# Graph attention in buckets of 128 edges, and router one-hots turned by TensorE

### What is the reference?

```python
def gt_layer(edge_index, embeds, qT, kT, vT, ln_s, ln_b):     # twice
    rows, cols = (edge_index[0], edge_index[1])
    ...
    att = jnp.clip(jnp.einsum('ehd,ehd->eh', q, k), -10.0, 10.0)
    expAtt = jnp.exp(att)
    attNorm = jax.ops.segment_sum(expAtt, rows, num_segments=n)[rows]
    att = expAtt / (attNorm + 1e-08)
    res = (att[..., None] * v).reshape(-1, d)
    agg = jax.ops.segment_sum(res, rows, num_segments=n)
    ...
# the router
    e = jax.nn.leaky_relu(a_src[src] + a_dst[dst], negative_slope=0.2)
    e_max = jax.ops.segment_max(e, dst, num_segments=M)
    ee = jnp.exp(e - e_max[dst])
    denom = jax.ops.segment_sum(ee, dst, num_segments=M)
    alpha = ee / (denom[dst] + 1e-16)
    msg = h[src] * alpha[:, :, None]
    agg = jax.ops.segment_sum(msg, dst, num_segments=M)...
```

### What does the change do?

Five things are changed. The graph of attention rounds its buckets to 128 edges instead of 256, so that each edge tile has a node tile of its own: 1620 edge tiles, 405 steps a layer; its list of owners has 1620 entries. In attention each tile's product has its own PSUM region and its own addition: four additions a step instead of two, the first two of them placed ahead of the weighing, and TensorE signals after every two tiles. The router sum's node one-hots are no longer compared out by VectorE: TensorE transposes the other one-hots into PSUM, and ScalarE copies them to six buffers instead of four. The order of VectorE's work in both loops changes accordingly. The scratch for DMA descriptors is halved to 8192 bytes a partition.

```diff
-    def __init__(self, nc, name, key, other, edges, parts, nodes):
+    def __init__(self, nc, name, key, other, edges, parts, nodes, pair):
...
-        self.room = RUN - 1 + PAIR * LANES - 1
-        bound = (edges + self.tiles * self.room) // (PAIR * LANES)
-        self.pairs = bound + bound % 2
-        self.edge_tiles = PAIR * self.pairs
+        self.pair = pair
+        self.room = RUN - 1 + pair * LANES - 1
+        bound = (edges + self.tiles * self.room) // (pair * LANES)
+        self.edge_tiles = GROUP * -(-bound * pair // GROUP)
+        self.pairs = self.edge_tiles // pair
...
@@ attend @@
-        per = GROUP // PAIR
+        per = GROUP
...
-                wait(pe, m["added"], 2 * (k - 2) + 2)
-                for p in range(GROUP // PAIR):
-                    for e in range(PAIR):
-                        ins = pe.matmul(ps_sum[j % 2][0:NODE_TILE, p * 256:p * 256 + SUMS],
-                                        hot[:, j, PAIR * p + e, :], vals[:, j % 2, PAIR * p + e, :],
-                                        start=e == 0, stop=e == PAIR - 1)
-                ins.then_inc(m["summed"], 1)
+                for h in range(2):
+                    wait(pe, m["added"], per * (k - 1) + 2 * h + 2)
+                    for i in range(2):
+                        ins = pe.matmul(ps_sum[h][0:NODE_TILE, i * 256:i * 256 + SUMS], hot[:, j, 2 * h + i, :],
+                                        vals[:, j % 2, 2 * h + i, :], start=True, stop=True)
+                    ins.then_inc(m["summed"], 1)
...
-            def add_sums(k, r, j):
-                dve.wait_ge(m["summed"], k + 1)
-                for p in range(per):
-                    a = at(acc, numbers.of(k * per + p))
-                    wait(dve, m["added"], 2 * k + p)
-                    dve.tensor_tensor(a, a, ps_sum[j % 2][0:NODE_TILE, p * 256:p * 256 + SUMS], ALU.add)\
+            def add_tile(e):
+                def add(k, r, j):
+                    a = at(acc, numbers.of(k * per + e))
+                    dve.wait_ge(m["summed"], 2 * k + e // 2 + 1)
+                    wait(dve, m["added"], per * k + e)
+                    dve.tensor_tensor(a, a, ps_sum[e // 2][0:NODE_TILE, e % 2 * 256:e % 2 * 256 + SUMS], ALU.add)\
                         .then_inc(m["added"], 1)
-                numbers.load((k + 1) * per)
-            edge_steps(dve, total, [(0, dots), (2, near_hot), (0, sum_dots), (-1, weigh), (1, one_hot), (0, clip),
-                                    (-2, add_sums)], lambda n: side.vector(dve, n), side.last)
+                    if e == per - 1:
+                        numbers.load((k + 1) * per)
+                return add
+            edge_steps(dve, total, [(0, dots), (2, near_hot), (-2, add_tile(0)), (0, sum_dots), (-2, add_tile(1)),
+                                    (-1, weigh), (-2, add_tile(2)), (1, one_hot), (0, clip), (-2, add_tile(3))], lambda n: side.vector(dve, n), side.last)
...
@@ neighbour_sum @@
+            def turn(k, r, j):
+                pe.wait_ge(m["near_hots"], k + 1)
+                wait(pe, m["one_hots"], k - 1)
+                for e in range(WIDE):
+                    ins = pe.transpose(ps_hot[j % 2][:, e, 0:NODE_TILE], hot_t[:, j % 2, e * LANES:(e + 1) * LANES],
+                                       c.ident16[0:NODE_TILE, 0:NODE_TILE])
+                ins.then_inc(m["turned"], 1)
...
-            steps(pe, [(1, load_tiles), (-5, add_up), (1, fetch)])
+            steps(pe, [(1, load_tiles), (-5, add_up), (1, fetch), (1, turn)])
...
+            def one_hot(k, r, j):
+                act.wait_ge(m["turned"], k + 1)
+                wait(act, m["summed"], (k - HOTS) + 1)
+                act.copy(hot[:, k % HOTS], ps_hot[j % 2][:, :, 0:NODE_TILE]).then_inc(m["one_hots"], 1)
+            steps(act, [(-3, high), (-4, middle), (-1, exps), (0, one_hot)])
...
-            def one_hot(k, r, j):
-                wait(dve, m["summed"], (k - 4) + 1)
-                dve.tensor_tensor(hot[:, k % 4], node_no[:], g.loc[:, bass.ds(k * WIDE, WIDE)].unsqueeze(2)
-                                  .broadcast_to([LANES, WIDE, NODE_TILE]), ALU.is_equal).then_inc(m["one_hots"], 1)
-
...
             steps(dve, [(0, gather_info), (-6, add_sum(0)), (-1, leaky), (-6, add_sum(1)), (2, near_hot), (-6, add_sum(2)),
-                        (-2, one_hot), (-6, add_sum(3)), (-6, load_tiles)])
+                        (-6, add_sum(3)), (-6, load_tiles)])
...
-        gnn = Graph(nc, "gnn", ins["src"], ins["dst"], 200000, NODE_TILE, 6250)
+        gnn = Graph(nc, "gnn", ins["src"], ins["dst"], 200000, NODE_TILE, 6250, 1)
...
-        gat = Graph(nc, "gat", ei[1], ei[0], 131072, NODE_TILE, 6250)
+        gat = Graph(nc, "gat", ei[1], ei[0], 131072, NODE_TILE, 6250, PAIR)
...
-    nc = bacc.Bacc("TRN2", target_bir_lowering=False, num_devices=1)
+    nc = bacc.Bacc("TRN2", target_bir_lowering=False, num_devices=1, dynamic_dma_scratch_size=8192)
```

More of the change, by code:

```diff
@@ L342, in _ @@
             dve.tensor_scalar(rows_i[:], rows_i[:], 4, None, ALU.arith_shift_right)
-            chain(dve.tensor_scalar(tiles_i[:], tiles_i[:], 8, None, ALU.arith_shift_right))
+            chain(dve.tensor_scalar(tiles_i[:], tiles_i[:], 6 + g.pair, None, ALU.arith_shift_right))
             dve.tensor_copy(rows_f[:], rows_i[:])
@@ L356, in _ @@
             dve.tensor_copy(base16[:, 1, :], base_i[:].rearrange("m b w -> m (b w)")).then_inc(m["digits_out"], 1)
-            chain(dve.scalar_tensor_tensor(out=dest[:, 0:BUCKETS], in0=tile0[:, 0:BUCKETS], scalar=float(PAIR * LANES),
+            chain(dve.scalar_tensor_tensor(out=dest[:, 0:BUCKETS], in0=tile0[:, 0:BUCKETS], scalar=float(g.pair * LANES),
                                            in1=sums(2), op0=ALU.mult, op1=ALU.add))
@@ L389, in _ @@
                 .then_inc(m["dest_ready"], 1)
-            owners = ps_b[0:1].rearrange("o (a x) -> o a x", a=2)[:, :, 0:g.pairs // 2]
-            dve.tensor_scalar(tiles_sb[:].rearrange("o (a x) -> o a x", a=2), owners, float(g.tiles - 1), None,
-                              ALU.min).then_inc(m["tile_ready"], 1)
+            for h, ps in enumerate((ps_a, ps_b)):
+                owners = ps[0:1].rearrange("o (a x) -> o a x", a=2)[:, :, 0:g.pairs // 4]
+                last = dve.tensor_scalar(tiles_sb[:, h * (g.pairs // 2):(h + 1) * (g.pairs // 2)]
+                                         .rearrange("o (a x) -> o a x", a=2), owners, float(g.tiles - 1), None, ALU.min)
+            last.then_inc(m["tile_ready"], 1)
             for i in range(blocks + 3):
@@ L468, in _ @@
                               start=True, stop=True)
[L469 to L472, removed]
+            for a in range(4):
+                part, ps = g.pairs // 4, (ps_a, ps_b)[a // 2]
+                ins = pe.matmul(ps[0:1, a % 2 * 512:a % 2 * 512 + part], s.ones16[0:BUCKETS, :],
+                                past_tile[:, a * part:(a + 1) * part], start=True, stop=True)
             ins.then_inc(m["dests"], 1)
@@ L760, in fetch_q @@
                 wait(pe, m["prods"], k - 1)
-                for p in range(per):
[L762 to L765, removed]
+                for e in range(per):
+                    ins = pe.matmul(ps_q[j % 2][:, e * D:(e + 1) * D], hot_t[:, j % 2, e * LANES:(e + 1) * LANES],
+                                    at(qs, numbers.of(k * per + e)), start=True, stop=True)
                 ins.then_inc(m["q_ready"], 1)
@@ L788, in exps @@
                 act.activation(weights, scores, ACT.Exp).then_inc(m["exps"], 1)
-                wait(act, m["summed"], k - 1)
+                wait(act, m["summed"], 2 * (k - 1))
                 act.activation(vals[:, j % 2, :, D:SUMS], scores, ACT.Exp).then_inc(m["exps_out"], 1)
@@ L809, in one_hot @@
                     dve.wait_ge(m["node_nos"], 1)
-                wait(dve, m["summed"], (k - SLOTS) + 1)
+                wait(dve, m["summed"], 2 * ((k - SLOTS) + 1))
                 dve.tensor_tensor(hot[:, j], over(node_no, GROUP), own_tile(g, k), ALU.is_equal)\
@@ L827, in weigh @@
                 dve.wait_ge(m["exps"], k + 1)
-                wait(dve, m["summed"], k - 1)
+                wait(dve, m["summed"], 2 * (k - 1))
                 dve.tensor_tensor(vals[:, j % 2, :, 0:D].rearrange("p e (h d) -> p e h d", d=HEAD),
@@ L838, in clip @@
                     .then_inc(m["clips"], 1)
-            def add_sums(k, r, j):
-                dve.wait_ge(m["summed"], k + 1)
-                for p in range(per):
-                    a = at(acc, numbers.of(k * per + p))
-                    wait(dve, m["added"], 2 * k + p)
-                    dve.tensor_tensor(a, a, ps_sum[j % 2][0:NODE_TILE, p * 256:p * 256 + SUMS], ALU.add)\
-                        .then_inc(m["added"], 1)
-                numbers.load((k + 1) * per)
-            edge_steps(dve, total, [(0, dots), (2, near_hot), (0, sum_dots), (-1, weigh), (1, one_hot), (0, clip),
-                                    (-2, add_sums)], lambda n: side.vector(dve, n), side.last)
```

(26 more changed lines are left out.)

### What does the profiler show before the change?

The page is one execution under the profiler, slowest core; times in us unless marked ns, Lnnn a source line. Parts: engine busy times, 40 slices in busy tenths (PEclk is TensorE's granted clock), DMA queues, the critical chain, the costliest instruction groups (busy, mean ns, idle before and its releaser), DMA issues. The chain is left out here.

```text
span 9086.3 us, 105073 instructions
## 1 busy us (share of the span) xinstructions
PE 5324.7 (59%) x27325; PEld 4227.5 (47%) x27325; DVE 5841.4 (64%) x15899; ACT 1129.0 (12%) x4107; POOL 4962.2 (55%) x5420
## 2 busy tenths in 40 slices
PE   6979555455444554455555555555557777777541
PEld 3646344444444444344444444445435555555341
DVE  8988455555555555666666666666755555555797
ACT  0000200000000000200000000000222222222231
POOL 2424166666666666355555656555335555555793
PEclk6555877777777777777777777777658888887655
DMA  1000443334343333333333333333332222222336
GB/s 28 4 7 5 111 109 108 108 106 109 110 110 107 110 109 106 90 102 102 103 104 102 104 102 105 103 102 102 107 56 48 50 47 48 46 51 47 84 103 168
DMA packets 504021, 777.10 MB, mean 86 GB/s; under 512 B 121545, under 2 KB 364222, under 8 KB 503442
## 3 DMA queue, kind: packets, MB, share of 16 engines
q0 software_dynamic: 202656, 454.22, 19.3%
q1 hardware_dynamic: 292838, 304.95, 13.0%
q10 hardware_dynamic: 7948, 11.21, 0.5%
HBM read 698.60 MB, written 71.36 MB: 85 GB/s over the span
## 5 line engine op out<-in xcount | busy, mean ns | idle before, releaser
L700 POOL DMA_INDIRECT att_kv_e<-kv,gnn_idx x3336 | 3170.5, 950 | 2272.7 <-DVE att_vals L829 1102.7
L777 PE MATMUL att_ps_sum<-att_vals,att_hot 128*125 128x136 f32 x6672 | 1397.4, 370 | 2381.6 <-DVE att_vals L829 1924.8
L777 PEld LDWEIGHTS att_ps_sum<-att_vals,att_hot 128*125 128x125 f32 x6672 | 1201.0, 258 | 2581.4 <-DVE att_vals L829 2062.8
L700 POOL DMA_INDIRECT max_rows<-rows,gat_idx x1128 | 1064.7, 944 | 946.5 <-ACT src_sb L1841 430.4
L802 DVE TENSOR_TENSOR att_prod<-att_ps_q,att_kv_e 128x512 f32<-128x512 f32 x834 | 570.2, 684 | 1352.8 <-remote 786.7
L764 PE MATMUL att_ps_q<-qs,att_hot_t 125*128 x6672 | 1188.0, 333 | 103.5 <-issue 75.6
L764 PEld LDWEIGHTS att_ps_q<-qs,att_hot_t 125*128 125x128 f32 x6672 | 1124.1, 251 | 116.0 <-issue 115.5
L1863 DVE CUSTOM_DVE_ANT_0 max_junk<-max_far,max_ps_b 125x256 bf16<-125x256 bf16 x2256 | 800.4, 417 | 480.4 <-PE max_ps_b L1827 237.7
L845 DVE TENSOR_TENSOR acc<-acc,att_ps_sum 125x136 f32 x1668 | 488.6, 293 | 684.6 <-DMA gat_bases<-gat_base 438.7
L788 ACT ACTIVATE att_ps_dve<-att_clipped 128x32 f32<-128x32 f32 x834 | 167.7, 201 | 4326.3 <-DVE att_clipped L837 3036.3
L1827 PE MATMUL max_ps_b<-max_a_t,pick_head 12*125 12x512 bf16 x1128 | 384.0, 458 | 412.6 <-ACT max_a_t L1836 336.1
(11 more groups left out here) (447 smaller groups left out, 7168.0 us busy)
## 6 DMA issues: line engine op xcount, KB each, us to landing
att_local<-gnn_loc_rows SPq DMA_DIRECT2D x834, 128.0 KB
att_kv_e<-kv,gnn_idx POOLq DMA_INDIRECT x3336
max_local<-gat_loc_rows SPq DMA_DIRECT2D x282, 128.0 KB
gs_local<-gat_loc_rows SPq DMA_DIRECT2D x141, 256.0 KB, 3.3
outs<-ex_y SPq DMA_DIRECT2D x25, 896.0 KB
max_rows<-rows,gat_idx POOLq DMA_INDIRECT x1128
ans_late<-outs SPq DMA_DIRECT2D x11, 896.0 KB
ans_early<-outs SPq DMA_DIRECT2D x8, 896.0 KB
```

What stands on the lines that cost most here:

```text
L700: pool.indirect_dma_start(rows(j, e), None, source, bass.IndirectOffsetOnAxis(ap=g.idx[:, t:t + 1], axis=0))\
L777: ins = pe.matmul(ps_sum[j % 2][0:NODE_TILE, p * 256:p * 256 + SUMS], hot[:, j, PAIR * p + e, :], vals[:, j % 2, PAIR * p + e, :], start=e ...
```

### What were the times without the change?

| | |
|---|---|
| median of three runs | 9096.05 us (9064.2 to 9096.16) |
| profiled execution, its own time | 9088.18 us |
| its span | 9086.3 us |
| busy: PE, DVE, ACT, POOL | 59%, 64%, 12%, 55% |
| granted TensorE clock, mean | 0.713 |
| attention, first to last product | 1117.4 to 6491.3 us |
| router sum, first to last node one-hot | 8526.0 to 8930.7 us |

### Faster or slower?

Run time stayed within half a per cent, up by 0.36%.

| | before | after |
|---|---|---|
| median | 9085.47 us (9064.2 to 9096.21) | 9115.64 us (9098.81 to 9126.82) |
| ratio, 95% interval | | 1.0036 [1.0026, 1.0045] |
| profiled execution, its span | 9086.3 us | 9115.8 us |
| busy: PE, DVE, ACT, POOL | 59%, 64%, 12%, 55% | 62%, 64%, 13%, 52% |
| granted TensorE clock, mean | 0.713 | 0.705 |

The account below looks back on a forecast made before the run. The prediction took attention to be bound by a loop of waits, and VectorE to be full in the router sum. 9096 - 45 (attention) - 85 (router sum) = about 8966 us; it predicted 8960, 8 times in 10 between 8870 and 9030.

Parts of the forecast that it names:

- Twenty-four steps fewer: Attention: rounding to 128 leaves 405 steps a layer instead of 417; 24 fewer at 6.39 us, -153 us.
- The other two additions fall into idle time: Attention: the two additions not ahead of the weighing, and twice as many register loads, fit idle VectorE time; no cost.
- Two additions ahead of the weighing: Attention: two additions between product and weighing lengthen each three-step turn by 0.45 us, +122 us, perhaps partly hidden.
- a loop of waits: Attention: product, weighing, then slot refill bound the step, not an engine; about 19.2 us a turn of three steps.
- the wait at the product: Attention: VectorE stands idle for gathered rows, 8.31 us in the stretch cited.
- Router sum, -85 us: Router sum: VectorE's node one-hots and GpSimd's wait for them go; 2.3 us a step for about 2.9, 141 steps.
- The halved scratch should not matter: Gathers: the halved descriptor scratch costs nothing with 16 gathers in flight; no profile row shows it.
- the rival with 9400 us: Gathers: smaller scratch makes GpSimd wait half a microsecond on each gather, perhaps 9400 us; slower at all: 0.06.
- Side work and sort, +10 us: Around attention: side work outlasting the 405 steps, and the sort's longer pair list, add 10 us.

### Why was the prediction wrong?

The change left the kernel 0.36% slower where 1.5% faster was forecast, because the additions in the attention loop, their order above all, give back what the saved steps bring: with all four at the end of the step, and nothing else changed, the kernel took 8986.2 us, 0.9897 [0.9874, 0.992] of before. The parts in ratios, each from two kernels that differ in it: router sum with the smaller scratch -0.53%; 24 attention steps fewer -1.40%; four additions a step instead of two +0.90%; these additions spread through the step instead of all at its end +1.39%. They add up to +0.36% because each starts from the kernel where the one before it ends, so the sum proves nothing. The second and third share a run that was timed when the kernel before took 9258.3 us and not 9080; what is wrong in one by that is wrong the other way in the other.

The forecast missed by 156 us. Its largest steps to fail are the two additions that it put at nothing (82 to 90 us) and the router sum, whose gain it took over whole (35 us short); the rest are the steps saved, 26 us less than forecast, and the two additions ahead of the weighing, 28 us more than the forecast took for them once part was thought hidden.

**Twenty-four steps fewer, at the mean step of 6.39 us, -153 us: nearly right.** With 12 steps a layer put back into the kernel with all additions last, the ratio rose from 0.9897 to 1.0037: 127 us, 5.3 us a step. With the 90 us below for the additions the profiles give 157 us instead, so the runs do not tell 5.3 from 6.4 us a step. (2639 us for 413 products are 412 steps of 6.41 us; the slip changes nothing.)

**"The other two additions fall into idle time": failed.** They were set at nothing since VectorE is busy 64% of the time. At equal order and equal number of steps, four additions in place of two cost 0.90%, about 82 us, and 90 us in the profiles of two runs timed side by side (the signals of the sums by halves are in both). The idle time does not lie where the new work goes: three steps run back to back, and then it comes in one or two long pieces.

**"Two additions ahead of the weighing lengthen each turn by 0.45 us, +122 us, perhaps partly hidden": the size came out, the mechanism did not.** The forecast saw a loop of waits: product, weighing, and only then the next gathers. Between VectorE's product and its weighing there are 0.41 us more, near the 0.45 forecast, and spreading the additions costs 1.39%, 126 us, with nothing hidden. That this meets the +122 us is luck. But two additions put ahead of the weighing in the kernel before cost 0.12% [0.02, 0.22]. And with three additions put behind the weighing, so that it follows the product by 1.60 us as it did before, only 44 of the 126 us came back. The decisive run kept the order of the changed kernel and gave VectorE a useless fill of 1.2 us in each step: 9115.6 us became 8871.3, 0.9773 [0.9755, 0.979] of before. A delay on VectorE of three times the two additions made the kernel faster, so the sum of waits around the product and the weighing cannot be what sets the time.

**What does, as far as the runs show: the stops.** VectorE works off three steps in 3.9 us each, while GpSimd needs 5.0 us for the four gathers of one. VectorE then stops, and does not start again when the rows are there but when TensorE's signal comes that queries are ready, in layer 1 a median 2.3 us behind GpSimd's last gather (0.7 us before the change) and 10.6 us behind the recorded end of TensorE's products. GpSimd, which has filled all slots, waits until VectorE has restarted and weighed. Counted over the same 2560 us of layer 1 (idle times over 0.5 us ahead of a gather), GpSimd stood still 163 times for 551 us before, 146 times for 674 us after (a mean of 3.4 and 4.6 us), 158 times for 596 us with the additions last, and 136 times for 475 us with the fill. In these layers GpSimd either gathers or stands still, so the count tells where the time goes and not why.

What makes the stops longer or shorter goes with VectorE's pace. In layer 1 of four kernels with 405 steps and the same order on TensorE, a VectorE step without a stop takes 3.87 us in the changed kernel, 4.47 with three additions behind the weighing, 5.13 with all four last, where each waits for the one before it, and 5.23 with the fill; the kernels took 9115.6, 9071.0, 8986.2 and 8871.3 us. So a pace closer to GpSimd's 5 us goes with less time in stops, and the fill, which changes nothing else in the program, speaks for the pace as the cause. It is not all: the last two differ by 0.1 us in pace and by 115 us in time, which no run explains. Without gathers the waits vanish: 3.86 us a step in layer 1, and 17.8 us of idle time ahead of all 810 products.

The forecast took the wait at the product for one for gathered rows. In layer 1 the view of the waits puts 782.7 us of them down to "remote", a source that it cannot name. The record of the semaphores has TensorE's signal as the last in 141 of 143 long waits before the change and in all 126 after, and the packets of the rows had ended at least 4.6 us earlier. Another order on TensorE does not help: with the queries put ahead of half of the sums the kernel took 9372.8 us, 3.2% more than before, and the stop stands ahead of an addition instead.

**Open.** Why TensorE's signals arrive late while gathers are in flight is not settled; the runs show that they do, and that without gathers they come 0.015 us behind the recorded end. How late they come varies without the change too: with nothing but the smaller scratch, timed when the kernel before took 9258.3 us, the median was 2.4 us behind the last gather, at 1.0012 of its time. The Trainium skill, "Perfetto Trace Analysis", section "Tensor Engine Instruction (MATMUL, LD_WEIGHTS)", says that the end of a matmul in a profile is computed and the semaphore is pushed when PSUM has acknowledged the writes. The trace agrees as far as the signal comes behind the recorded end; the page gives no size, and here it is a median 10.6 us in the long waits of layer 1. Nor was the fill tried in the kernel before: it may gain there too, and it raised the mean gather from 953 to 1036 ns, so what it would be worth without that is unknown. That the fill also pays by something else than pace is not excluded.

**Router sum, -85 us: right in the stage, too high in the whole.** The forecast took away VectorE's node one-hots and, with them, GpSimd's wait for them. The stage went from 416.8 to 337.7 us, 2.4 us a step where 2.3 was estimated. VectorE fell from full to 71% of the stage and GpSimd to 72%; TensorE is the busiest at 80%, as the forecast had it among the next limits. GpSimd's subtraction fell from a mean of 1216 to 251 ns. The Trainium skill, "SBUF — State Buffer", section "Who interferes with whom", names the shared port pair of VectorE and GpSimd as an exclusive lock; the trace agrees, by the 1216 ns beside the one-hot and the 251 ns without it. But the router sum alone, with the small scratch, brought the kernel only 50 us: about 11 of the missing 34 us are the scratch's, and in the one profile layer 1 took 31 us and the router's maximum 12 us more. Why they did is open.

**"The halved scratch should not matter", and the rival with 9400 us.** The forecast reasoned from 16 gathers in flight. By the packets, two are in flight when GpSimd is done with one (three at most), since the rows have landed 1.4 to 2.9 us behind the last gather of a step in layer 1 before. Alone the smaller scratch costs 0.12% [0.01, 0.22], 14 us by the medians. The rival, half a microsecond on every gather, did not come about: a gather takes 953 ns for 950.

**Side work and sort, +10 us: about right.** The stretch from the last product to the router's maximum grew by 13 us, the one up to the first product, in which the sort lies, shrank by 3.

### What carries over to other kernels?

Where one engine runs ahead of the one that feeds it, stops, and restarts on a late signal, its mean idle time does not price an edit: measure the length and number of the feeder's stops, and see whether a slower pace shortens them. An edit that rounds work down should be timed with the old order of instructions as well as with the new, since an order can take back all that the rounding saves. Before a wait is put down to the slowest input, the semaphores should say which signal came last; a fill of useless work of known length on the suspected engine is a cheap test of whether its speed helps at all. A wait labelled "remote" names no source.

### What did the runs show of the hardware that was not expected?

- A slower VectorE made the kernel faster: 1.2 us of fill in each of 810 steps, 992 us in all, took 2.6% off (ratio to the kernel before 1.0036 without, 0.9773 with it).
- TensorE's signals for the queries came a median 10.6 us behind the recorded ends of its products, in the long waits of layer 1 with indirect gathers, and 0.015 us behind them when there were none.
- With the fill, 282 of the 3240 gathers took GpSimd over 1.4 us, where none did without it, and the mean was 1036 ns for 953. Of the 282, 280 began while a fill ran and ended 0.95 to 1.10 us behind its end, about the length of a whole gather; 497 others that began during a fill took under 1.4 us.
- Halving the scratch for DMA descriptors cost 0.12% [0.01, 0.22], with mostly two gathers in flight by the packets.
